# GpSimd joins a unit's blocks by four adds in place of five, in a recommender tower with a cross network

**Profile.** One profiled execution on the slowest core, in us unless ns is written; L12 is line 12 of the kernel. 1 busy time (PEld: TensorE's weight loads), 2 busy tenths in 40 slices (PEclk: granted clock), 3 DMA queues, 4 the chain that ended last, 5 costly groups with the idle time before them and its releaser, 6 DMA issues.

```text
span 1382.4 us, 25724 instructions
## 1 busy us (share of the span) xinstructions
PE 1272.5 (92%) x5816; PEld 1003.2 (73%) x5816; DVE 1180.9 (85%) x3485; ACT 861.1 (62%) x2765; POOL 1057.9 (77%) x958
## 2 busy tenths in 40 slices
PE   0088999999999999999999999999999999999997
PEld 0056677787768877787777877788777877788786
DVE  1278999978998899988999789988999799988981
ACT  1146677657765587657766577665875577665772
POOL 7368888886888868887788878888688876654571
PEclk9998999999999999999999999999999999999998
DMA  9541242113221132113212142111321231211000
GB/s 252 139 103 38 56 93 57 59 32 83 54 57 58 51 67 62 55 42 67 76 57 59 30 86 62 44 58 52 82 64 38 59 66 61 61 50 51 6 1 0
DMA packets 135638, 86.03 MB, mean 62 GB/s; under 512 B 107750, under 2 KB 116304, under 8 KB 135434
## 3 DMA queue, kind: packets, MB, share of 16 engines
q1 hardware_dynamic: 124360, 79.66, 21.0%
q0 software_dynamic: 9984, 2.58, 2.0%
q10 hardware_dynamic: 1168, 2.56, 0.5%
HBM read 77.09 MB, written 10.79 MB: 64 GB/s over the span
## 4 chain that ended last, share of the span: by engine, by line
PE 60%; DVE 13%; POOL 10%; issue 9%; ACT 4%; SPq 1%; DMA 1%; DVEq 1%; POOLq 0%; ACTq 0%
PE p_y L854 14%; PE p_y L856 13%; PE p_y L855 13%; DVE sum_y L557 10%; POOL emb L417 6%; PE p_top L771 5%; PE p_cross L760 3%; PE p_x L832 3%; PE p_x L833 3%; PE p_x L834 3%; ACT scaled_y L632 2%; DVE prod L508 2%; POOL scaled_y L431 1%; POOL scaled_y L435 1%; PE p_top L795 1%
## 5 line engine op out<-in xcount | busy, mean ns | idle before, releaser
L632 ACT ACTIVATE scaled_y<-p_y,x0R 128x128 f32<-128x128 f32 x2048 | 583.0, 377 | 235.0 <-PE p_y L856 189.8
L557 DVE SCALAR_TENSOR_TENSOR sum_y<-p_y,x0R,sum_y 128x128 f32<-128x128 f32 x2432 | 670.5, 338 | 50.9 <-PE p_y L856 50.0
L854 PE MATMUL p_y<-w_high,x_high 128*128 128x512 f32 (+1 forms) x1280 | 552.6, 432 | 32.8 <-DVE sum_y L557 19.7
L856 PE MATMUL p_y<-w_high,x_low 128*128 128x512 f32 (+1 forms) x1280 | 498.5, 389 | 0.0
L855 PE MATMUL p_y<-w_low,x_high 128*128 128x512 f32 (+1 forms) x1280 | 498.4, 389 | 0.0
L417 POOL DMA_INDIRECT emb<-in_tbl,ids_sb x312 | 327.6, 1050 | 112.4 <-issue 71.6
L854 PEld LDWEIGHTS p_y<-w_high,x_high 128*128 128x128 f32 x1280 | 241.4, 189 | 143.7 <-DVE sum_y L557 74.8
L856 PEld LDWEIGHTS p_y<-w_high,x_low 128*128 128x128 f32 x1280 | 241.0, 188 | 52.1
L855 PEld LDWEIGHTS p_y<-w_low,x_high 128*128 128x128 f32 x1280 | 242.6, 190 | 44.4
L610 ACT ACTIVATE prod_high<-prod 117x512 fp32r<-117x512 f32 x224 | 143.5, 640 | 209.9 <-DVE prod L508 204.8
L435 POOL TENSOR_TENSOR scaled_y<-scaled_y,sum_y 128x512 f32<-128x512 f32 x128 | 194.8, 1522 | 43.9 <-DVE sum_y L557 35.6
(11 more groups left out here) (50 smaller groups left out, 720.6 us busy)
## 6 DMA issues: line engine op xcount, KB each, us to landing
pair_b<-x_twice SPq DMA_DIRECT2D x64, 702.0 KB
pair_a<-x_twice SPq DMA_DIRECT2D x32, 234.0 KB
pair_b<-x_twice SPq DMA_DIRECT2D x32, 234.0 KB
emb<-in_tbl,ids_sb POOLq DMA_INDIRECT x312
x_twice<-emb SPq DMA_DIRECT2D x64, 78.0 KB, 3.7
x_rows<-emb_df ACTq DMA_DIRECT2D x8, 312.0 KB, 3.3
x0R<-x_rows SPq DMA_DIRECT2D x16, 156.0 KB, 5.6
f_fg<-in_L_rec_f SPq DMA_DIRECT2D x2, 760.5 KB
```

Source lines behind the costliest of these rows:

```text
L557: dve.scalar_tensor_tensor(sum_y[:, u % 2, i, :], p_y[k % YBANKS][:, i * P:(i + 1) * P], x0R[:, UG * g + u, f:f + 1], scaled_y[:, u % 2, 0 ...
L632: last = act.activation(scaled_y[:, u % 2, a, i, :], p_y[k % YBANKS][:, i * P:(i + 1) * P], ACT.Copy, scale=x0R[:, UG * g + u, BF * b + i: ...
L854: pe.matmul(bank, x1_high[:, g % 2, columns], high, start=True, stop=False)
L856: pe.matmul(bank, x1_low[:, g % 2, columns], high, start=False, stop=True).then_inc(y_ready, 1)
```

**Timings so far.**

- median of 3 runs: 1380.43 us (1376.57 to 1381.34)
- profiled execution: 1384.25 us, span 1382.4 us, TensorE's granted clock 0.991
- busy: PE 1272.5 us (92%), DVE 1180.9 us (85%), ACT 861.1 us (62%), POOL 1057.9 us (77%)
- chain that ended last: PE 60%, DVE 13%, POOL 10%, issue 9%, ACT 4%
- GpSimd's adds, mean of one, 128 of each: 1312, 1446 and 1522 ns (512 columns), 908 ns (256 columns)
- GpSimd's gathers: 312, 1050 ns each
- ScalarE's blocks (L632), idle until x2T: 43.3 us in 27 waits
- TensorE's weight loads for layer 2 (L854), idle until sum_y: 74.8 us in 159 waits

**Task.**

```python
# B = 1024 samples, F = 39 fields, D = 16, three layers of M = 128 maps
e = jnp.stack([tbl_f[ids[:, f]] for f in range(39)], axis=1)      # (1024, 39, 16)
x0 = xk = e
for W in (f0, f1, f2):
    g = xk.shape[1]
    z = jnp.einsum('bfd,bgd->bfgd', x0, xk).reshape(b, f * g, d)
    cur = jnp.einsum('bpd,pm->bmd', z, W)
    outs.append(cur)
    xk = cur
r = jnp.sum(jnp.concatenate(outs, axis=1), axis=-1)               # (1024, 384)
h = jnp.concatenate([r, dense_ctx], axis=1)
h = jnp.maximum(h @ W_top1 + b_top1, 0.0)
h = jnp.maximum(h @ W_top2 + b_top2, 0.0)
y = h @ W_top3
```

**Modification.** ScalarE's and DVE's results of a unit now lie in one tile of five blocks, DVE's sum as the last. GpSimd waits for all of them, adds the last two blocks onto the two before them in one instruction of 1024 columns, then one block of 512 columns onto another, then halves twice as before. Before, the first add waited for ScalarE's third block and the second for its fourth, and only the third for DVE's sum.

```diff
-    JOINS = 5
+    JOINS = 4
...
-        scaled_y = sb("scaled_y", [P, 2, ACTS, BF, P])
-        sum_y = sb("sum_y", [P, 2, BF, P])
+        scaled_y = sb("scaled_y", [P, 2, ACTS + 1, BF, P])
...
+        sum_y = scaled_y[:, :, ACTS]
...
-                pool.wait_ge(scaled, value(ACTS * n + 3))
+                pool.wait_ge(scaled, value(ACTS * (n + 1)))
+                pool.wait_ge(summed, value(SUMS * (n + 1)))
+                pool.tensor_tensor(blocks[:, 1:3], blocks[:, 1:3], blocks[:, 3:5], ALU.add).then_inc(joined, 1)
+                pool.wait_ge(joined, value(JOINS * n + 1))
                 pool.tensor_tensor(blocks[:, 1], blocks[:, 1], blocks[:, 2], ALU.add).then_inc(joined, 1)
-
-                pool.wait_ge(scaled, value(ACTS * n + 4))
-                pool.wait_ge(joined, value(JOINS * n + 1))
-                pool.tensor_tensor(blocks[:, 1], blocks[:, 1], blocks[:, 3], ALU.add).then_inc(joined, 1)
-
-                pool.wait_ge(summed, value(SUMS * (n + 1)))
                 pool.wait_ge(joined, value(JOINS * n + 2))
-                pool.tensor_tensor(blocks[:, 1], blocks[:, 1], sum_y[:, u % 2], ALU.add).then_inc(joined, 1)
-                pool.wait_ge(joined, value(JOINS * n + 3))
                 pool.tensor_tensor(blocks[:, 1, 0:2], blocks[:, 1, 0:2], blocks[:, 1, 2:4], ALU.add).then_inc(joined, 1)
                 if UG * g + u == GATHERS_FROM and has_second_next(c):
 
                     gather_waits(c + 2)
-                pool.wait_ge(joined, value(JOINS * n + 4))
+                pool.wait_ge(joined, value(JOINS * n + 3))
 
                 wait(pool, cross_summed, UG * (group(c, g) - 1))
                 pool.tensor_tensor(x2T[:, g % 2, u, :], blocks[:, 1, 0, :], blocks[:, 1, 1, :],
```

**Effect.** Run time went up by 2.6%.

The changed kernel takes 1417.42 us (1416.65 to 1419.41) beside 1380.88 us for the kernel before: a ratio of 1.0256, 95% interval 1.0237 to 1.0276, so 36.5 us or 2.6% slower. The forecast was 1387 us, in a range of 1379 to 1395 us.

A forecast was written before the change was run, and what follows sets the result against it. TensorE, over 90% busy, sets the pace and waits most for DVE's sums. The tail's 2.5 us plus 4 us at the chunk edges make 6.5 us, so 1387 us, range 1379 to 1395 us.

The forecast's parts named there:

- The tail: At the kernel's end all four adds stand behind the last sum, so the tail grows by 2.5 us, certain.
- The wide add at 2.4 us: GpSimd's add of 1024 columns, at 2.2 ns a column and 0.16 us fixed, takes about 2.4 us.
- The wait of ScalarE for x2T at the chunk's edges: With three gathers a unit, ScalarE's x2T comes 1.3 us later; 0.6 us a chunk edge, 7 edges: 4 us.
- The late start of the joins: In the unit opening the three-gather stretch, the wide add waits for the sums; the next join begins 2.5 us later.
- The way named for a faster kernel: Wide add escapes DVE's interference once, not twice; joins 0.6 us shorter, edge waits shrink 1 us each: 1375 us, chance 0.12.

**Why the prediction was wrong.**

**The main cause** of the 36.5 us is how long GpSimd's add keeps DVE out, and the forecast had no term for it: it asked what DVE does to GpSimd's adds and not what the longer add does to DVE. While GpSimd runs an add, an operation of DVE that reads two tensors from SBUF and has not got in ahead of it does not proceed: each of the 37 such operations of the changed kernel that took over 1.5 us ended 0.54 to 0.57 us after one of GpSimd's adds had ended. The add of 1024 columns lasts 2.4 us where the add before lasted 1.3 us, so the longest of DVE's `prod_low` went from 2.3 to 3.3 us. DVE frees the PSUM banks in order; with a stall of 2.6 us all five are full and TensorE stands for 2.4 us, where it had no gap of 2 us in the steady part before. Its gaps of over 1 us went from 9.7 to 42.6 us between 120 us and the last block of layer 2, which ended 32.2 us later. What shows it: with the wide add done as two of 512 columns and a wait between them the kernel took 1395.4 us, and without that one wait, when the two ran into each other and DVE again waited for both (3.4 us), 1423.0 us (1.0093 and 1.0277 of the kernel before on the same chip). And with DVE's two operations replaced by ones that read a single tensor, the changed kernel took 1340.7 us and the kernel before 1343.1 us. The Trainium skill, "SBUF — State Buffer", section "Who interferes with whom", has the rule: a DVE instruction with two SBUF inputs contends with a GpSimd instruction that reads SBUF, and the port pair that they share is "an exclusive lock". This trace agrees, with 0.55 us from the end of the add to the end of DVE's operation at both lengths of the add.

**The sum of DVE's waiting hardly grew.** Added up over all 448 two-input operations, the time above 0.68 us was 83 us before and 87 us after. It came in larger pieces, and some of them fell on units in which DVE sets the pace (the 14th unit of a chunk, 9.7 to 13.7 us, 20.4 of the 32.2 us over all chunks), while the 3rd to 9th units, which TensorE fills with layer 3 and the top layers, hid theirs and changed by 0.1 us at most in the third chunk.

**TensorE's clock added to it.** After 8 of the 14 waits of 2 us or more the granted clock went to 0.50, 1.2 GHz, for up to 3.4 us, where matmuls follow each other every 0.43 us in place of 0.23, so about 1.6 us more are lost (3.4 times 1 - 0.23 / 0.43), an estimate of 13 us over the kernel. With a wait of 2.4 us that makes 4.0 us, just what the 14th unit took more in three chunks (9.7 to 13.7 us); in the two chunks where the same wait was not followed by a fall it took 2.4 us more (12.1 us). Before, there was no such fall in the steady part, and with the two adds and the wait between them there was one. The 32.9 us that the gaps grew by and these 13 us make 46 us, 14 us more than the 32.2 us: TensorE must have lost less between the long gaps. Its weight loads waited for DVE's sums 94 times in place of 159, but what made up the 14 us was not worked out.

**The tail, forecast at 2.5 us: right.** From the last sums to the last x2T it took 5.0 us in place of 2.6, 2.4 us more. Of these 0.9 us were won back behind x2T, where the kernel took 25.6 in place of 26.5 us; the forecast did not count on that.

**The wide add at 2.4 us: right, alone.** It took 2.34 us at the end of the kernel and 2.4 us wherever DVE kept away, and 2.64 us in the mean.

**The wait of ScalarE for x2T at the chunk's edges, forecast to grow by 1.3 us and to cost 4 us in all: wrong.** It fell, from 43.3 to 12.8 us over the kernel. DVE's own stalls had made the units longer, and GpSimd was ready in time. Where those stalls were short, with two adds of 512 columns and a wait between them, ScalarE waited 53.4 us; even there the waits at four chunk edges kept their 3.4 to 3.5 us, and the new waits, 0.9 and 0.6 us, stood in the 14th and 15th units. The forecast spoke of DVE's interference only as something that lengthens GpSimd's adds. The kernel before had shown it: DVE's `prod` averaged 868 ns and took as much as 2.37 us, for work of 0.67 us.

**The late start of the joins, the base of that step: no cost without the collisions, 13 us at most with them.** With DVE's two operations reading one tensor each, the kernel with late joins was not slower than the one with early joins. With collisions and two short adds it was 13 us slower, of which the tail explains 2.4 us. Of the rest, the 15th unit of a chunk took 10.4 us in place of 8.8 in six chunks (9.6 us, in part given back elsewhere); how much of it is the late start and how much the collisions was not separated.

**The way named for a faster kernel** had the wide add escape DVE once in place of twice. It did not: DVE lengthened a join's adds of 512 columns and more by 0.40 us before (1312 + 1446 + 1522 less the 1302 + 1293 + 1290 ns of the kernel before with one-input operations on DVE) and by 0.44 us after (2641 + 1494 less 2401 + 1293 ns).

**What to carry to other kernels.**

Fusing two GpSimd instructions into one saves a fixed cost of some 0.3 us there, but makes the longest time that DVE's two-input operations can be held twice as long; where DVE frees the buffers that TensorE needs, ask for the longest stall, not for the sum. Splitting the add in two helped only with a wait between the halves (DVE's longest operation 2.4 us in place of 3.5); four adds of 256 columns let DVE in without a wait (1.7 us), but took GpSimd so much longer that the kernel came to 1427 us. A stall that TensorE's own work hides is free, as in the units with the top layers here; one that isn't hidden can cost TensorE its clock on top of the wait.

**What was not expected of the hardware.**

- Two adds of GpSimd on different data with no wait between them overlapped by 0.05 us, and DVE's operation behind them waited for both (3.44 us); with a wait on the first one's semaphore DVE got in after the first (1.78 us). With four adds of 256 columns and no wait, DVE's longest operation was 1.71 us, so it did get in somewhere; why there and not between two adds stays open.
- An operation of DVE that came in the last 0.3 us of a gather, just ahead of a wide add, either ran in 0.68 us or waited for the whole add (3.3 us), from the same distance within 0.01 us. Where it ran, the wide add took 3.2 us in place of 2.4: the one that did not get in waited.
- TensorE's clock fell to half after 8 of 14 waits of 2.1 to 3.5 us with full work on either side, and stayed there for up to 3.4 us. Two waits of 2.37 us, at 383.6 and 549.3 us, had full work around them alike; only the second was followed by a fall. In the kernel before, with no gap over 1.65 us in the steady part, it never fell.
